# Row stage of a convolution-attention and expert block: the stores of x plus bias given out by GpSimd in place of SP

## What was changed

The two stores of x + bo of a step leave SP's program and stand in GpSimd's, behind the add that makes the tile and behind the inverse deviation of the same step. Their source, destination and semaphore stay.

```diff
@@ SP, by_rows
                     sp.dma_start(x_in[:, q.par], token_rows(x_t, q)).then_inc(x_load[q.par], 16)
-                q = s.plus(3)
-                if q.valid:
-                    need(sp, xb_ready, q.index + 1)
-                    for h2 in range(2):
-                        sp.dma_start(by_column(xb_t, q, h2), xb_st[64 * h2:64 * h2 + 64, q.par]
-                                     ).then_inc(xb_stored[q.par], 16)
                 q = s.plus(1)
@@ GpSimd, by_rows
                     inverse_deviation(0, TT, stat1, q.index, 1e-6, eps1, rstd1)
+                    need(pool, xb_ready, q.index + 1)
+                    for h2 in range(2):
+                        pool.dma_start(by_column(xb_t, q, h2), xb_st[64 * h2:64 * h2 + 64, q.par]
+                                       ).then_inc(xb_stored[q.par], 16)
```

## What the kernel has to compute

```python
x = x + conv_attention(ln_c(x), ...)          # softmax attention along rows, then along columns,
                                              # plus a 5x5 depthwise convolution of v; then Wo and bo
t = t + expert_ffn(ln_t(t), ...)              # 8 experts, top 1, capacity 1.25

def conv_attention(x, ...):
    q, k, v = x @ Wq.T + bq, (x @ Wk.T + bk) * scaling, x @ Wv.T + bv
    lepe = conv5x5(v) + blepe
    v1  = softmax(q k^T along w + mask_w) v
    out = softmax(q k^T along h + mask_h) v1 + lepe
    return out @ Wo.T + bo
```

## The kernel as it stood

| what | value |
|---|---|
| median time of three runs | 4698.77 us |
| time of the profiled execution | 4698.08 us |
| its span | 4696.3 us |
| TensorE busy, share of the span | 87% |
| VectorE, ScalarE, GpSimd busy | 68%, 55%, 46% |
| one issue of a store of x + bo on SP (median of 256) | 0.607 us |
| one such store from issue to landing (median) | 3.5 us |
| first and last of these stores | 25.2 us, 1191.0 us |

### Its profile

How to read it: one execution, slowest core, us unless ns; L and a number is a source line. 1 busy time by engine, 2 the same in 40 slices (tenths; PEclk the granted TensorE clock), 3 DMA queues, 4 the chain that set the end, 5 groups by cost and what they waited for, 6 DMA issues and landing times.

```text
span 4696.3 us, 140281 instructions
## 1 busy us (share of the span) xinstructions
PE 4097.5 (87%) x55380; PEld 3760.9 (80%) x55380; DVE 3199.8 (68%) x6028; ACT 2600.0 (55%) x6569; POOL 2176.7 (46%) x2266
## 2 busy tenths in 40 slices
PE   7989999899898778778787871999999999999996
PEld 6889888888787677777777871988988898988995
DVE  6778777787433357666766871777777777777775
ACT  5767777777433366666666750444444444444443
POOL 2222222222000044666666875455656565655665
PEclk9999999999898889898888985999999999999998
DMA  6778777777699976655665542123131313122000
GB/s 183 219 210 223 214 207 223 214 220 220 154 240 277 252 214 200 187 170 136 186 194 184 139 111 92 32 107 114 45 113 43 111 45 118 44 107 105 9 1 1
DMA packets 834068, 688.28 MB, mean 147 GB/s; under 512 B 385464, under 2 KB 790352, under 8 KB 825024
## 3 DMA queue, kind: packets, MB, share of 16 engines
q1 hardware_dynamic: 738656, 510.49, 38.3%
q0 software_dynamic: 60000, 127.81, 8.0%
q10 hardware_dynamic: 34816, 41.95, 3.7%
HBM read 637.40 MB, written 292.67 MB: 198 GB/s over the span
## 4 chain that ended last, share of the span: by engine, by line
PE 55%; SPq 12%; DMA 11%; issue 9%; DVE 7%; POOL 5%; ACT 1%; DVEq 0%; POOLq 0%; ACTq 0%
PE ps_t L836 12%; PE ps_s L819 12%; PE ps_p L761 4%; SPq L486 4%; PE ps_s L630 4%; PE ps_t L642 3%; PE ps_p L729 3%; PE ps_p L702 3%; DMA tok_g<-slot_table,slots_of 3%; PE ps_t L654 3%; DMA gate_logits<-lg_st 3%; DMA x_in<-in_x 2%; PE ps_p L690 2%; PE ps_s L729 2%; SPq L492 2%
## 5 line engine op out<-in xcount | busy, mean ns | idle before, releaser
L836 PE MATMUL ps_t<-w2x,h_high 128*128 128x256 f32 x4544 | 852.8, 289 | 32.2 <-DVE h_low L1324 32.2
L836 PEld LDWEIGHTS ps_t<-w2x,h_high 128*128 128x128 f32 x4544 | 725.2, 195 | 44.4 <-DVE h_low L1324 38.1
L836 PE MATMUL ps_t<-w2x,h_low 128*128 128x256 f32 x2272 | 650.6, 286 | 0.0
L979 ACT ACTIVATE h_raw<-ps_s,w1x 128x512 f32<-128x512 f32 x568 | 391.4, 689 | 448.5 <-PE ps_s L819 431.9
L819 PE MATMUL ps_s<-fT_high,w1x 128*128 128x512 f32 x2272 | 618.4, 394 | 4.8 <-issue 1.9
L859 ACT ACTIVATE r_ex<-r_sc,r_max 128x64 f32<-128x64 f32 x2048 | 504.2, 335 | 212.7 <-DVE r_max L1053 212.7
L1324 DVE TENSOR_TENSOR h_low<-h_raw,h_high 128x512 fp32r<-128x512 f32 x568 | 383.1, 687 | 336.3 <-ACT h_high L982 336.3
L1441 POOL TENSOR_TENSOR xb_st<-x_in,bo_sb 128x512 f32<-128x512 f32 x128 | 170.0, 1328 | 774.7 <-DMA x_in<-in_x 774.7
L859 ACT ACTIVATE c_ex<-c_sc,c_max 128x64 f32<-128x64 f32 x2048 | 501.8, 335 | 33.7 <-DVE c_max L1053 32.4
L1518 POOL DMA_INDIRECT xg<-out,tok_g x300 | 316.9, 1056 | 407.8 <-DVE yo L1312 220.4
L819 PEld LDWEIGHTS ps_s<-fT_high,w1x 128*128 128x128 f32 x2272 | 422.4, 188 | 99.4 <-issue 6.4
(11 more groups left out here) (188 smaller groups left out, 9433.8 us busy)
## 6 DMA issues: line engine op xcount, KB each, us to landing
band<-in_bands ACTq DMA_DIRECT2D x128, 320.0 KB, 6.0
v_rows<-v_st SPq DMA_DIRECT2D x256, 132.0 KB, 2.7
v_in<-v_rows SPq DMA_DIRECT2D x128, 264.0 KB
x_in<-in_x SPq DMA_DIRECT2D x128, 256.0 KB, 4.0
xb_rows<-xb_st SPq DMA_DIRECT2D x256, 128.0 KB, 3.5
q_cols<-r_q SPq DMA_DIRECT2D x128, 256.0 KB, 3.3
k_cols<-r_k SPq DMA_DIRECT2D x128, 256.0 KB, 3.9
lepe_rows<-big SPq DMA_DIRECT2D x64, 512.0 KB, 10.3
```

What stands on the lines that cost most here:

```text
L836: last = nc.tensor.matmul(ps_t[:, C * i:C * i + C], x_[:, f, rows], w2_hl[par][w_][:, f, :], start=(k == 0), stop=(k == 3 * FB - 1))
L979: nc.scalar.activation(h_raw[:, f, :], ps_s[:, f % 2, :], ACT.Relu, bias=b1_sb[par][:, f:f + 1]).then_inc(relu_done, 1)
```

## Forecast, written ahead of the run

The prediction took SP's queue and TensorE as near bounds of the row stage: about 74 us of stores on the path, TensorE's cap 83 us, less a little for unchanged DMA traffic, giving 4635 us, range 4580 to 4695 us.

## On the chip

The kernel now needs 0.58% less time.

The changed kernel takes 4673.5 us, the median of seven runs (4661.69 to 4677.15), against 4696.01 us for the kernel before (seven runs, 4693.83 to 4718.18). The ratio is 0.9942 with a 95% interval of 0.9924 to 0.996: faster by 19 to 36 us. The profiled executions took 4677.15 us (span 4675.4) and 4698.08 us (span 4696.3).

The account below looks back on a forecast made before the run.

Parts of the forecast that it names:

- SP's queue is a bound of the row stage: Row stage: SP's lines hold over 34% of the chain of waits; SP is a bound, but not the only one.
- GpSimd has room for the two issues: Row stage, GpSimd: two issues at 0.55 us each, 1.1 us a step, fit into its 4.8 us wait for x.
- strongest rival: GpSimd's queue: issuing the two takes some 5 us, every step 0.5 us longer, 4760 us; chance of slower 0.07.
- The stores hold about 74 us of the path: Row stage, SP's two store issues: 6.2% of the chain, 62 us over 1000 us, about 74 us over the stage.
- the "little": Row stage: unsized deduction because 77% busy DMA engines move the same bytes and x is still fetched two steps ahead.
- TensorE caps the gain at 0.65 us a step, 83 us: Row stage: TensorE, busy about 8.7 us of a 9.35 us step, limits the gain to 0.65 us a step, 83 us.

## Afterwards

### Why the prediction was wrong in size

The forecast was 4635 us, 64 us less than the 4698.77 us known then; 4673.5 us were measured, 22.5 us less (19 to 36 by the interval), with the row stage 28.5 us shorter by the traces. The direction came as forecast, the size did not. The main cause: the move took the issues of the two stores from SP but left their bytes in flight beside SP's own transfers, and these bytes cost the changed kernel's row stage 51 us (1141.9 us with them, 1090.8 us with a sixteenth of them).

- **SP's queue is a bound of the row stage: right.** Its issues filled 8.56 us of a step of 9.32 us in the kernel before. With a third of the projections to q and k left out there, some 122 us of TensorE's work at its full pace, the time stayed at 4695 us (ratio 0.9985, 0.9965 to 1.0005), so TensorE did not set the pace; over 52% of the chain of waits then stood at SP's lines.
- **GpSimd has room for the two issues: right.** They were forecast at 1.1 us a step and took 1.27; GpSimd still waited 3 to 4 us for x in the steps shown. With the issues kept and only a sixteenth of the bytes stored, the row stage was as short as with no stores at all (1090.8 and 1090.3 us). The forecast's strongest rival, that GpSimd would take some 5 us for the two, did not come: none of the 256 issues took over 0.701 us.
- **The stores hold about 74 us of the path, and moving them gives these back less a little for the same bytes on busy DMA engines: this step failed.** The 74 us are the 6.2% of the chain of waits that stood at the two issues; the "little" taken off for the traffic was some 10 us. It is far more. With the stores moved and nearly all their bytes gone, the row stage was 80 us shorter than before, near the 74 us; with the bytes kept it was 28.5 us shorter. TensorE's steps tell the same: the shortest that recurs is 8.20 us, and what the steps took beyond that, outside the turns of the loop over images, was 84 us before, 52 us after the move and 8 us with the small stores (7 us with none, where the kernel took 4621 us). The traces show where the relief went: of the 1.41 us a step that left SP, 0.75 us came back, because SP's other issues grew from 7.15 to 7.90 us a step; with the small stores they took 6.91 us. The median issue of two of the four pieces of v that SP stores in a step rose from 654 to 928 ns, and was 629 ns with the small stores. Given out by ScalarE in place of GpSimd, one step later, the full stores left the kernel at 4662 us, still 41 us above the kernel without stores.
- The Trainium skill, "DMA: Bandwidth & Descriptors", section "Issuing engines are not separate DMA queues", says that DMAs from any engine run on the same 16 DMA engines and that several issuers only save the issuers' time. The trace agrees as far as it goes: SP's issuing fell by 0.66 us a step, and the transfers went on costing the stage 45 to 51 us from another queue. That both queues run on the same 16 engines no run here tests.
- **TensorE caps the gain at 0.65 us a step, 83 us: near by accident.** The loss outside the turns, 84 us, was what there was to gain, but the cap was not made of that. TensorE's busy time of 8.7 us a step, taken as its floor, held matmuls at less than the full clock (0.94 and 0.97 granted on average); the step's floor is 8.20 us. And part of its idle time was no reserve for SP to fill: 44 us of the stage's loss before and 46 us after stand at the five turns of the loop. Written out without the loop, the changed kernel took 4619 us, and the loss at the turns was 7.6 us.
- **What stays open.** By what way the stores in flight lengthen SP's issues was not isolated; that they do is a comparison of traces, while the cost of their bytes was measured by taking them away. That was done in the changed kernel only: what the bytes cost while SP still gave the stores out was not measured, so the closeness of 80 and 74 us may be chance. Why a turn of the loop stops TensorE was not tested beyond taking the loop away.

### What to carry to other kernels

Moving DMAs to an idle engine's queue gives back the issuing time, not the transfers: before forecasting, ask what part of an issue line's share of the chain goes with the issuer and what part stays with the bytes; here, with the DMA engines 77 to 81% busy, 51 us stayed. A chain that runs over one engine for 85% of its length can still hide a supplier just under it; here leaving out some 122 us of that engine's work gave 31 us, and leaving out the stores gave 52. List the starts of an engine's steps: the shortest gap that recurs is the floor, and the gaps that stand out tell loop turns from late data.

### What the runs showed of the hardware that was not expected

- At a turn of the loop TensorE stood still for 5.33 us, and then its transposes ran at 1.09 in place of 0.60 us while the granted clock averaged 0.74 over 20 us. Five turns cost 41 to 48 us in all looped versions with the full matmuls; without the loop the granted clock was 1.00 from 400 to 1000 us.
- An issue on SP is not a fixed cost: the median for the same two of v's four pieces was 654 ns with all stores in SP's own queue, 629 ns with small stores in GpSimd's queue, 928 ns with full ones, and 984 ns with full ones in ScalarE's queue.
- GpSimd's queue moved its stores in 48 packets each (10284 for 214 stores), while with ScalarE's queue about 144 were counted for one (28808 for 201 stores from 200 to 1100 us); the kernel's times hardly differed (4673 and 4662 us).
